# Two norms of the second attention's input from one variance, and shorter row quantisation, in a fused two-layer gated transformer kernel

### What does this kernel compute?

```python
def _layernorm(x, axis=-1, eps=1e-05):
    m = jnp.mean(x, axis=axis, keepdims=True)
    v = jnp.var(x, axis=axis, keepdims=True)
    return (x - m) / jnp.sqrt(v + eps)

def qgroup(w):                       # groups of 128
    w2 = w.reshape(-1, GS)
    scales = jnp.clip(max(w2) - min(w2), 1e-05, None) / QMAX        # QMAX = 15
    base = jnp.clip(jnp.round(-min(w2) / scales), 0.0, QMAX)
    wq = (jnp.clip(jnp.round(w2 / scales) + base, 0.0, QMAX) - base) * scales
...
def rms(x, g):
    return x * jax.lax.rsqrt(jnp.mean(x * x, -1, keepdims=True) + EPS) * g
...
x = x + jnp.tanh(g_xattn[1]) * _L1_xattn_ref(_layernorm(x), ...)     # the residual ahead of the change
# _L1_ffn_ref(hidden_states = _layernorm(x)):
xn = rms(hidden_states, g1)
q, k, v = xn @ qgroup(w_q).T, qgroup(xn @ qgroup(w_k).T), xn @ qgroup(w_v).T   # per head; v = qgroup(v) later
... rotary embedding, causal softmax attention, o
h = hidden_states + o @ qgroup(w_o).T
hn = rms(h, g2)
... 8 experts, two per token, with quantised weights; returns h + moe
```

### What was edited?

- Norm: the variance of the RMS norm is computed from the layer norm's (ve2 = ve * eps + var, whose power -0.5 is the product of both scales), so nrm is made straight from x_tok in one pass. The order is by halves: statistics and nrm of half 0, statistics of half 1, the low part of half 0, nrm of half 1; the low part of half 1 is made behind the ranges of the keys. TensorE turns half 1 after the keys of half 0. The dummies around the transposes go from 26 + 3 to 12 + 5.
- hs, the layer norm's own result, is made behind the sum of the last unit (unit_sum(7)).
- Row quantisation, at each of its three places: base, lo and hi by two operations fewer; at the weights (m_scales) the scale is written straight to its place, and seven steps take the place of eight and a copy.

```diff
--- before.py
+++ after.py
@@ -138,6 +138,7 @@
         qs = {n: sb(f"q_{n}", [P, 32]) for n in ("max", "min", "scale", "recip", "base", "lo", "hi")}
         qm = {n: sb(f"m_{n}", [P, 2, MT]) for n in ("max", "min", "scale", "recip", "base", "lo")}
         msc = sb("msc", [P, MG])
+        ve2 = sb("ve2", [P, NT])
         rs2 = sb("rs2", [P, NT])
         wsc = sb("wsc", [P, 8])
         wscR = sb("wscR", [P, 8])
@@ -171,7 +172,7 @@
             "cst_in", "vec_in", "x_in", "ctx_in", "wo0_in", "w0_in0", "w0_in1", "gu_first", "gu_in", "d_in", "wx_in", "wl_in",
             "m_in0", "m_in1", "m_in8", "m_in9", "m_in10", "m_in11", "scr_in", "stored",
             "ctx_hi", "ctx_lo", "pool_set", "still_set", "tanh_done", "dve_set", "hi_set", "lo_set",
-            "dve_step", "ve_ready", "rstd_ready", "nrm_ready", "turned", "xh_ready", "xl_ready",
+            "dve_step", "ve_ready", "ve2_ready", "rstd_ready", "rstd2_ready", "nrm_ready", "turned", "xh_ready", "xl_ready",
             "x_new",
             "a_w_h", "a_w_l", "a_proj", "a_act", "a_dve", "a_scores", "a_max", "a_sub", "a_exp", "a_sum", "a_den",
             "a_norm", "a_attT", "a_attT_act", "a_attT_dve", "a_out", "a_out_act", "a_out_dve",
@@ -417,8 +418,11 @@
                     nc.gpsimd.tensor_scalar(w2r[:, p % 2, g, :], qB[:, k, :], msc[:, k:k + 1], None,
                                             ALU.mult).then_inc(s["m_deq"], 1)
 
+            for c in range(2):
+                h = slice(4 * c, 4 * c + 4)
+                pool.wait_ge(s["ve2_ready"], c + 1)
+                nc.gpsimd.tensor_tensor(rs2[:, h], ve2[:, h], half[:, h], ALU.pow).then_inc(s["rstd2_ready"], 1)
             rstd(3)
-            rstd(4, rs2)
 
             def scale_diagonals(c, h):
 
@@ -486,7 +490,7 @@
             m_scale(6)
             nc.gpsimd.memset(macc, 0.0).then_inc(s["m_acc"], 1)
             m_base(6)
-            rstd(5)
+            rstd(4)
             real_w2(1)
 
 
@@ -876,7 +880,7 @@
 
 
                 for c in halves:
-                    pe.wait_ge(s["nrm_ready"], 2 * (k if k < 3 else k + 1) + c + 1)
+                    pe.wait_ge(s["nrm_ready"], 2 * k + c + 1)
                     for t in range(4):
                         ins = T.transpose(ps[:, 4 + c, P * t:P * t + P], nrm[:, 4 * c + t, :], ident)
                     ins.then_inc(s["turned"], 1)
@@ -1180,9 +1184,9 @@
                 ins.then_inc(s["a_out"], 1)
 
 
-            keep_busy(4, 26)
-            turn_norm(3)
-            keep_busy(2, 3)
+            keep_busy(4, 12)
+            turn_norm(3, (0,))
+            keep_busy(2, 5)
 
             def keys_values(c, v, b):
 
@@ -1279,6 +1283,7 @@
 
             pe.wait_ge(s["xl_ready"], 7)
             keys_values(0, 0, 6)
+            turn_norm(3, (1,))
             pe.wait_ge(s["w_rot"], 1)
             rotate(0, 0)
             pe.wait_ge(s["xl_ready"], 8)
@@ -1563,11 +1568,9 @@
                 step(V.tensor_tensor(v["scale"], v["max"], v["min"], ALU.subtract))
                 step(V.tensor_scalar(v["scale"], v["scale"], 1e-5, 1.0 / QMAX, ALU.max, ALU.mult))
                 step(V.reciprocal(v["recip"], v["scale"]))
-                step(V.scalar_tensor_tensor(v["base"], v["min"], -1.0, v["recip"], ALU.mult, ALU.mult))
-                step(V.tensor_scalar(v["base"], v["base"], MAGIC, None, ALU.add))
-                step(V.tensor_scalar(v["base"], v["base"], MAGIC, 0.0, ALU.subtract, ALU.max))
-                step(V.tensor_scalar(v["base"], v["base"], QMAX, -1.0, ALU.min, ALU.mult))
-                step(V.tensor_scalar(v["lo"], v["base"], MAGIC, None, ALU.add))
+                step(V.tensor_tensor(v["base"], v["min"], v["recip"], ALU.mult))
+                step(V.tensor_scalar(v["base"], v["base"], MAGIC, MAGIC, ALU.add, ALU.min))
+                step(V.tensor_scalar(v["lo"], v["base"], MAGIC - QMAX, None, ALU.max))
                 if extra is not None:
                     extra()
                 V.tensor_scalar(v["hi"], v["lo"], QMAX, None, ALU.add).then_inc(done, 1)
@@ -1591,29 +1594,26 @@
 
                 slot = n % 2
                 v = {k: t[:, slot, :] for k, t in qm.items()}
-                sc_, mn, rc, bs = v["scale"], v["min"], v["recip"], v["base"]
-                for k in range(a, b):
+                sc_, mn, rc, bs = msc[:, MT * n:MT * n + MT], v["min"], v["recip"], v["base"]
+                for k in range(a, min(b, 7)):
                     if k == 0:
                         dve.wait_ge(s["m_red"], 2 * n + 2)
                         ins = V.tensor_tensor(sc_, v["max"], mn, ALU.subtract)
                     else:
-                        dve.wait_ge(s["m_step"], 7 * n + k)
+                        dve.wait_ge(s["m_step"], 6 * n + k)
                     if k == 1:
                         ins = V.tensor_scalar(sc_, sc_, 1e-5, 1.0 / QMAX, ALU.max, ALU.mult)
                     elif k == 2:
                         ins = V.reciprocal(rc, sc_)
                     elif k == 3:
-                        ins = V.scalar_tensor_tensor(bs, mn, -1.0, rc, ALU.mult, ALU.mult)
+                        ins = V.tensor_tensor(bs, mn, rc, ALU.mult)
                     elif k == 4:
-                        ins = V.tensor_scalar(bs, bs, MAGIC, None, ALU.add)
+                        ins = V.tensor_scalar(bs, bs, MAGIC, MAGIC, ALU.add, ALU.min)
                     elif k == 5:
-                        ins = V.tensor_scalar(bs, bs, MAGIC, 0.0, ALU.subtract, ALU.max)
+                        ins = V.tensor_scalar(v["lo"], bs, MAGIC - QMAX, None, ALU.max)
                     elif k == 6:
-                        ins = V.tensor_scalar(bs, bs, QMAX, -1.0, ALU.min, ALU.mult)
-                    elif k == 7:
-                        V.tensor_copy(msc[:, MT * n:MT * n + MT], sc_)
-                        ins = V.tensor_scalar(v["lo"], bs, MAGIC, None, ALU.add)
-                    ins.then_inc(s["m_stats" if k == 7 else "m_step"], 1)
+                        ins = V.tensor_scalar(bs, v["lo"], MAGIC, None, ALU.subtract)
+                    ins.then_inc(s["m_stats" if k == 6 else "m_step"], 1)
 
             def m_whole(n):
 
@@ -1816,8 +1816,8 @@
                                                  ALU.mult, ALU.add)
                 return ins
 
-            for c in range(2):
-                step(pre(c))
+            def variances(c):
+
                 h = slice(4 * c, 4 * c + 4)
                 for t in range(4 * c, 4 * c + 4):
                     ins = V.bn_stats(bst[:, t, :], x_tok[:, t, :])
@@ -1826,29 +1826,33 @@
                     ins = V.bn_aggr(bmv[:, t, :], bst[:, t, :])
                 step(ins)
                 V.tensor_scalar(ve[:, h], bmv[:, h, 1], LN_EPS, None, ALU.add).then_inc(s["ve_ready"], 1)
-            for c in range(2):
-                h = slice(4 * c, 4 * c + 4)
-                dve.wait_ge(s["rstd_ready"], 6 + c + 1)
-                step(V.tensor_tensor(gm[:, h], rs[:, h], rs[:, h], ALU.mult))
-                step(V.tensor_tensor(gm[:, h], gm[:, h], bmv[:, h, 1], ALU.mult))
-                V.tensor_scalar(ve[:, h], gm[:, h], LN_EPS, None, ALU.add).then_inc(s["ve_ready"], 1)
+                dve.wait_ge(s["ve_ready"], 6 + c + 1)
+                V.scalar_tensor_tensor(ve2[:, h], ve[:, h], LN_EPS, bmv[:, h, 1], ALU.mult,
+                                       ALU.add).then_inc(s["ve2_ready"], 1)
+
+            def centred(c, dst, scale):
+
                 for t in range(4 * c, 4 * c + 4):
-                    ins = V.tensor_scalar(hs[:, t, :], x_tok[:, t, :], bmv[:, t, 0:1], rs[:, t:t + 1],
+                    ins = V.tensor_scalar(dst[:, t, :], x_tok[:, t, :], bmv[:, t, 0:1], scale[:, t:t + 1],
                                           ALU.subtract, ALU.mult)
-                ins.then_inc(s["nrm_ready"], 1)
-            for c in range(2):
-                dve.wait_ge(s["rstd_ready"], 8 + c + 1)
-                dve.wait_ge(s["nrm_ready"], 6 + c + 1)
-                for t in range(4 * c, 4 * c + 4):
-                    ins = V.tensor_scalar(nrm[:, t, :], hs[:, t, :], rs2[:, t:t + 1], None, ALU.mult)
-                ins.then_inc(s["nrm_ready"], 1)
-            turn_lo(3, vec[:, V_G1:V_G1 + 1])
+                return ins
+
+            step(pre(0))
+            variances(0)
+            step(pre(1))
+            dve.wait_ge(s["rstd2_ready"], 1)
+            centred(0, nrm, rs2).then_inc(s["nrm_ready"], 1)
+            variances(1)
+            turn_lo(3, vec[:, V_G1:V_G1 + 1], halves=(0,))
+            dve.wait_ge(s["rstd2_ready"], 2)
+            centred(1, nrm, rs2).then_inc(s["nrm_ready"], 1)
 
             for p in range(2):
                 dve.wait_ge(s["kv_ps"], p + 1)
                 for what, op in (("max", ALU.max), ("min", ALU.min)):
                     V.tensor_reduce(qs[what][:, 4 * p:4 * p + 4], bank(6 + p).rearrange("p (g d) -> p g d", d=P), AX,
                                     op).then_inc(s["q_red"], 1)
+            turn_lo(3, vec[:, V_G1:V_G1 + 1], halves=(1,))
 
```

(7 more changed lines are left out.)

### Where does the old version spend its time?

How to read it: one execution, slowest core, us unless ns; L and a number is a source line. 1 busy time by engine, 2 the same in 40 slices (tenths; PEclk the granted TensorE clock), 3 DMA queues, 4 the chain that set the end, 5 groups by cost and what they waited for, 6 DMA issues and landing times.

```text
span 442.2 us, 8903 instructions
## 1 busy us (share of the span) xinstructions
PE 390.2 (88%) x3502; PEld 322.9 (73%) x3506; DVE 336.4 (76%) x762; ACT 203.2 (46%) x351; POOL 196.0 (44%) x201
## 2 busy tenths in 40 slices
PE   7787787888898999897878589999899899999996
PEld 3576565678766888764667568998688788878985
DVE  6579898989964675679899899964578878845435
ACT  3336575756652443340421445544634554644531
POOL 2033334343515877633354477882317444850220
PEclk9999999999998999999998689999999999999999
DMA  8502020101315332100000000004000000000001
GB/s 317 211 26 68 25 68 25 44 2 43 120 77 209 121 108 84 43 0 1 1 1 0 0 1 1 2 1 167 0 2 2 0 1 1 0 2 0 1 1 47
DMA packets 6519, 20.24 MB, mean 46 GB/s; under 512 B 968, under 2 KB 1224, under 8 KB 6224
## 3 DMA queue, kind: packets, MB, share of 16 engines
q1 hardware_dynamic: 6480, 19.70, 12.4%
HBM read 19.13 MB, written 0.56 MB: 45 GB/s over the span
## 4 chain that ended last, share of the span: by engine, by line
PE 46%; DVE 32%; POOL 8%; issue 7%; ACT 5%; DMA 1%; DVEq 0%; POOLq 0%; ACTq 0%
PE ps L1411 9%; PE ps L196 6%; PE ps L197 5%; PE ps L190 4%; PE ps L1112 4%; PE ps L192 4%; PE ps L191 3%; PE ps L1234 2%; DVE qB L1621 2%; PE ps L1275 2%; DVE den L1540 2%; POOL stg L337 2%; POOL rs L325 2%; DVE prob L1534 2%; DVE mx L1532 1%
## 5 line engine op out<-in xcount | busy, mean ns | idle before, releaser
L1411 PEld LDWEIGHTS ps<-q1s,hid 128*128 128x128 f32 (+1 forms) x512 | 63.8, 190 | 9.0 <-issue 4.5
L1411 PE MATMUL ps<-q1s,hid 128*128 128x128 f32 (+1 forms) x512 | 66.5, 277 | 1.3 <-DVE hid L2034 1.3
L2047 DVE SCALAR_TENSOR_TENSOR hid<-ps,msc,act 128x512 f32<-128x512 f32 x56 | 41.8, 748 | 29.2 <-PE ps L1411 25.9
L850 ACT ACTIVATE act<-ps,msc 128x512 f32<-128x512 f32 x56 | 38.3, 687 | 53.7 <-PE ps L197 50.2
L196 PE MATMUL ps<-xh,w13T 128*128 128x512 f32 x112 | 49.0, 437 | 4.0 <-ACT act L850 1.2
L197 PE MATMUL ps<-xl,w13T 128*128 128x512 f32 x112 | 44.1, 394 | 0.0
L499 POOL TENSOR_TENSOR room<-room,hid 128x512 f32<-128x512 f32 x14 | 17.8, 1274 | 54.0 <-DVE hid L2034 53.9
L331 POOL TENSOR_TENSOR prob<-prob,rden 128x512 f32<-128x512 f32 x24 | 24.7, 1042 | 38.3 <-DVE rden L1542 38.3
L388 POOL TENSOR_TENSOR hid<-hid,room 128x512 f32<-128x512 f32 x22 | 29.8, 1360 | 21.0 <-ACT room L702 10.2
L542 ACT ACTIVATE prob<-prob 128x512 f32<-128x512 f32 x26 | 16.3, 626 | 37.4 <-DVE prob L1932 21.8
L1717 DVE TENSOR_TENSOR hid<-act,ps 128x512 f32<-128x512 f32 x22 | 15.1, 685 | 21.0 <-ACT act L690 16.2
(11 more groups left out here) (270 smaller groups left out, 1056.6 us busy)
## 6 DMA issues: line engine op xcount, KB each, us to landing
room<-gates_dram SPq DMA_DIRECT2D x10, 512.0 KB, 5.2
stg<-wm_dram SPq DMA_DIRECT2D x8, 448.0 KB, 3.5
wst<-w_dram SPq DMA_DIRECT2D x8, 257.0 KB, 3.1
st<-wm_dram SPq DMA_DIRECT2D x4, 448.0 KB, 5.3
st<-wl_dram SPq DMA_DIRECT2D x1, 1280.0 KB, 9.5
room<-gu_dram SPq DMA_DIRECT2D x1, 1152.0 KB, 5.3
cT<-ctx_dram SPq DMA_DIRECT2D x2, 512.0 KB, 6.2
room<-d_dram SPq DMA_DIRECT2D x1, 704.0 KB, 6.5
```

What stands on the lines that cost most here:

```text
L850: nc.scalar.activation(act[:, c, :], bank(c), ACT.Silu, scale=msc[:, g:g + 1]).then_inc(s["m_act"], 1)
L1411: ins = T.matmul(ps[:, 6 + c, P * t:P * t + P], hid[r, c, P * t:P * t + P], w2T[r, m, :], start=(m == lo and t == 0), stop=(m == hi), skip ...
L2047: V.scalar_tensor_tensor(hid[:, c, :], bank(2 + c), msc[:, g:g + 1], act[:, c, :], ALU.mult, ALU.mult).then_inc(s["m_up"], 1)
```

### What were the times without the change?

| | |
|---|---|
| median of 3 runs (lowest to highest) | 444.82 us (443.9 to 445.55) |
| profiled execution, its own time | 444.03 us |
| its span in the trace | 442.2 us |
| busy: TensorE matmul / VectorE / ScalarE / GpSimd | 390.2 / 336.4 / 203.2 / 196.0 us |
| share of the chain that ended last: PE / DVE / POOL / issue / ACT | 46% / 32% / 8% / 7% / 5% |

### Faster or slower?

The edit saved 0.74% of the run time.

| | before | changed | ratio (95% interval) |
|---|---|---|---|
| first timing, median | 445.19 us | 441.96 us (441.69 to 443.07) | 0.9926 (0.9897 to 0.9955) |
| timed again beside other runs | 445.19 us (443.83 to 448.14) | 440.74 us (440.55 to 441.61) | 0.9905 (0.9872 to 0.9938) |
| profiled execution, its own time / span | 444.03 / 442.2 us | 443.07 / 441.3 us | |

The account below looks back on a forecast made before the run. VectorE was taken to mostly set the pace from 201 to 260 us, TensorE from 272 us. The norm stage's gain, other terms adding nothing, made 2.3 to 2.6 us: 442.2 us, range 439.4 to 444.6.

Parts of the forecast that it names:

- The norm stage brings the key scales 2.6 us forward: Norm stage: one-operation variance and half 0 straight to nrm start the key scales near 213.4 instead of 216.01 us.
- The two operations fewer in the first row bounds give nothing: First row bounds: 0.5 us saved, but ScalarE's and TensorE's round lets the key clip come only about 2.3 us earlier.
- The second row bounds fall before a wait for TensorE and give nothing: Second row bounds, at 250 us: the 0.5 us saved falls before a wait for TensorE, whose clock was 0.63 there.
- The residual pair (hs, 2.2 us) is free in VectorE's idle 2.33 us before the first hs add: Residual hs: its 2.2 us leave the norm stage and fit into VectorE's idle 2.33 us at the later place.
- The weights' shorter scales give nothing: Scales of the weights: the shorter form lies beside TensorE's work and gains zero.
- The danger of too few dummy matmuls: Norm stage: 17 dummies instead of 29 leave TensorE's keys and first rotations at its lower clock; time near 446.5 us.
- The clock's scatter around 248 us is most of the range: Around 248 us: scatter of the clock makes most of the forecast range, 439.4 to 444.6 us.

### Why the prediction came true, and where its steps missed

The forecast was 442.2 us, faster by 2.3 to 2.6 us; measured were 441.96 us (ratio 0.9926) and, timed again, 440.74 us (0.9905). That the first time lies within 0.3 us of the forecast is in part luck: the gains were 3.2 and 4.45 us and not 2.6, the forecast counted from an earlier median (444.82 us, now 445.19), and two terms that it put at nothing, a gain of 0.62 us and a loss of 0.32 us, partly cancel. The main cause is that VectorE sets the pace from the norm to the units' scores, and the change takes work out of that stretch and puts part of it where VectorE waits for TensorE. Most of it is the residual hs: with hs alone put back into the norm stage, the scales of the first keys and values (the key scales) came 2.29 us later, and TensorE started its keys just as early. The traces show 3.3 us between the first x_tok write of the norm and the last hs add (103.61 us before, 100.31 and 100.28 after), and nothing behind.

How the 3.3 us add up, from the profiles with one part undone, each read at a place up to which TensorE's clock was the same or nearly so:
- The residual hs out of the norm stage: 2.29 us at the key scales. With hs alone put back there the scales came 14.25 instead of 11.96 us behind the first x_tok write, and the device time was that of the kernel before (ratio 1.0005), more than this term explains (see what stays open). This is the largest term.
- The rest of the norm (one variance, one pass to nrm, order by halves): 0.54 us, from 14.79 to 14.25. The order by halves alone is worth 0.57 us there: without it, and with 26 + 3 dummy matmuls around the transposes instead of 12 + 5, the scales came at 12.52. That leaves about nothing for the single variance and pass: the eight nrm operations take 2.23 us from x_tok, where the old ones took 1.65 from hs, against a few small operations saved.
- The two operations fewer in the first row bounds: 0.62 us. With the old quantisation in the changed kernel the second scales (of the later keys and values) came at 43.16 instead of 42.54 us.
- The remainder of the 3.62 us at that point, 0.17 us. It is put down to TensorE's clock, which between 28 and 42 us behind the first x_tok write was 0.88 in the profile before and 1.00 in the changed kernel; no run isolates it.
- Given back at the end: 0.32 us, by hs at its late place. With hs left out, first x_tok write to last hs add took 99.96 us instead of 100.28.

Step by step:
- **The norm stage brings the key scales 2.6 us forward.** Right in mechanism and nearly in size: 2.83. Half 0 went through as reckoned (keys 3.8 us earlier). But the prediction led to it by the early start of the keys and did not say what each part brings. The runs show that TensorE's early start is worth little in itself, and that most of the gain is the 2.3 us of hs that VectorE no longer does there.
- **The two operations fewer in the first row bounds give nothing, since ScalarE's and TensorE's round holds the key clip.** Wrong. It rested on 0.51 us of "issue" (time without a wait that the profile shows) in the chain at 224.18 us, read as a wait of the clip, and had the clip come only 2.3 us earlier; it came 3.46 us earlier, from 23.47 to 20.01 us behind the first x_tok write. The clip began at 224.69, right as the operation before it (q2s, from 224.03 for 0.73) let go, and a like piece of 0.51 us stands in the chain after where VectorE is busy: it was no wait. The 0.62 us came through in full, the main reason why the traces gained 3.3 us instead of 2.3 to 2.6.
- **The second row bounds fall before a wait for TensorE and give nothing.** Right. With the old quantisation the changed kernel was 0.62 us later ahead of them and 0.64 us behind them.
- **The residual pair (hs, 2.2 us) is free in VectorE's idle 2.33 us before the first hs add.** The place was right, the size was not. GpSimd's weight work runs at the same time, and the eight operations took 6.54 us instead of the 2.26 that they take with GpSimd idle. The slack behind took up most of it, all but 0.3 us.
- **The weights' shorter scales give nothing, as they lie beside TensorE's work.** Wrong in the first attention, though by device time next to nothing came of it. VectorE sets the pace there, and two heads took 20.6 us instead of 20.86. In the one profile with the short form in which TensorE's clock held at 1.00 from 36 to 42 us (the changed kernel without hs), the norm began at 199.97 us; with the old form and the same clock it began at 201.22 to 201.31 us in three profiles. That is a gain of 1.25 us or more. But in the other six profiles with the short form the clock was 0.72 to 0.76 there, and the norm began at 201.21 us or later. With the old form it fell so in one of four (0.72, norm at 202.71 us). Whether the short form brings the fall about is not shown. Put into the kernel before by itself, the short quantisation gave a ratio of 1.0006 (0.9981 to 1.0030); in its profile a further fall (0.83 from 115 to 125 us) put the norm at 202.16 us. At the last unit the longer scales would push the late hs by 0.3 us.
- **The danger of too few dummy matmuls.** It did not come in the changed kernel, where TensorE idled 1.32 us ahead of the transposes and its clock is 1.00 from 200 to 224 us. But it is real: with both halves normalised and turned together and 12 + 5 dummies TensorE idled 2.80 us, its clock was 0.57 from 209 to 213 us, and the kernel took 446.44 us; with 26 + 3 dummies it took 443.25 us. So the order by halves is also what makes 17 dummies enough.
- **The clock's scatter around 248 us is most of the range.** Right in kind, but not in place alone: the clock also fell or held from one profile to the next at 36 to 42 us, at 115 to 125 us (0.83 or 1.00) and some 30 us behind the first x_tok write. The changed kernel with the old quantisation, profiled twice, took 101.22 and 102.96 us from the first x_tok write to the last hs add; the longer one had a clock of 0.75 where the other had 1.00.

What stays open: undoing one part took back more device time than its distance says. The short quantisation is worth 1.1 us of the changed kernel by the trace (0.91 to the last hs add, 0.20 behind), and up to 1.25 us more ahead of the norm where the clock holds, and yet without it the ratio to the kernel before was 0.9996. With hs put back, the stage lost 2.0 us in a fall of the clock beside the 2.3 us of work. With the halves together and 26 + 3 dummies the ratio was 0.9953 against 0.9905, for 0.8 us in the traces. Between 28 and 42 us behind the first x_tok write the clock fell in both profiles of the kernel before, in the three with a part of the norm stage undone (hs put back, and both versions with the halves together) and in one of two with the old quantisation, but in neither of the changed kernel, nor in the one without hs, nor with the short quantisation alone. That fits a changed kernel that is spared them more often, which could also make the 4.45 us of the second timing out of 3.3 us in the traces; with one or two profiles of each it is not shown, and neither is why.

### What carries over to other kernels?

Where one engine sets the pace of a stretch, work whose result is needed much later belongs behind that stretch, into the engine's own wait for another; here that was worth 2.3 us, against about half a microsecond for all the finer reordering of the norm. Read a chain's "issue" beside the engine's timeline before it is called a wait. Ahead of such a move, look at what GpSimd does at the new place, and at what slack lies behind it. When a change takes work from one engine, check TensorE's granted clock in every stretch that it touches: an order or a number of dummies that leaves it idle a little longer can cost more than the change brings.

### What did the runs show of the hardware?

- **VectorE behind GpSimd.** Eight operations that scale 128x128 float32 from SBUF to SBUF took 2.26 us with GpSimd idle and 6.54 us beside GpSimd's 128x512 and 128x896 operations and its memset. The fourth ended at 294.20 us, in the gap of 0.25 us between GpSimd's memset and its next operation, a fifth started in that gap, and the last three began from 296.01 us on, when that one was over (294.32 + 1.68). The Trainium skill, "SBUF — State Buffer", section "Who interferes with whom", says that VectorE in its 2-port modes and GpSimd share one pair of ports, held by whichever starts first for its whole instruction. These rows agree: of the eight, all but the first ended just behind a GpSimd operation or in a stretch without one. Rows of the kernel before do not fit "whole instruction": beside three powers of GpSimd on 128x4 (3.05 us in one row) the same scaling ran at 1.11 us for four, and the measurement decides.
- **Such a wait moves from one operation to the next.** With the old bounds, q_lo (128x8) took 1.21 us beside GpSimd's addition for qbd and the four clips after it 1.24 us; with the short bounds q_lo took 0.31 us and the clips 2.20 us. The sum is 2.45 and 2.51 us, so the long q_lo was no saving to be had. The Trainium skill, "SBUF — State Buffer", section "Who interferes with whom", names tensor_scalar, the operation of both, among those that can take the pair; here that shows in q_lo and in the clips alike.
- **The clock.** A wait of 1.87 us ahead of the same scores was followed by 1.89 us for 16 matmuls (granted clock 1.00, the level of 2.4 GHz) in the changed kernel and by 3.52 us (0.51, the level of 1.2 GHz) with hs put back into the norm stage; and the changed kernel with the old quantisation had 1.00 over four microseconds in one execution and 0.75 at about the same place in the next.
